# Where a decoder's self-attention stage loads, stores and copies: four moves in its program order

**Profiler page.** The page is one execution under the profiler, slowest core; times in us unless marked ns, Lnnn a source line. Parts: engine busy times, 40 slices in busy tenths (PEclk is TensorE's granted clock), DMA queues, the critical chain, the costliest instruction groups (busy, mean ns, idle before and its releaser), DMA issues. The chain is left out here.

```text
span 1004.8 us, 16405 instructions
## 1 busy us (share of the span) xinstructions
PE 841.5 (84%) x5488; PEld 512.1 (51%) x5488; DVE 638.0 (63%) x1062; ACT 464.7 (46%) x645; POOL 510.1 (51%) x344
## 2 busy tenths in 40 slices
PE   4668888876579999999999999999999986189940
PEld 3445555544355555555555555555555434167730
DVE  1666768674438778787787877787877547212216
ACT  1454656552236465555555565646555412123210
POOL 4021211120046777768686867777686905614542
PEclk9979999998789999999999999999999998589985
DMA  6791040413331011110101010111101011123404
GB/s 212 184 204 34 15 116 5 115 36 104 86 110 53 29 51 43 35 52 26 52 26 52 26 52 26 52 37 41 52 26 42 1 43 34 50 72 90 132 22 125
DMA packets 77471, 64.47 MB, mean 64 GB/s; under 512 B 5047, under 2 KB 65583, under 8 KB 77309
## 3 DMA queue, kind: packets, MB, share of 16 engines
q1 hardware_dynamic: 71708, 56.86, 20.7%
q0 software_dynamic: 3040, 6.11, 1.9%
q10 hardware_dynamic: 2688, 1.05, 0.4%
HBM read 35.59 MB, written 27.90 MB: 63 GB/s over the span
## 5 line engine op out<-in xcount | busy, mean ns | idle before, releaser
L1182 POOL TENSOR_TENSOR psum<-psum,probsx 128x1024 f32<-128x1024 f32 (+1 forms) x128 | 313.5, 2450 | 11.1
L395 DVE TENSOR_REDUCE halves<-mx 128x2 f32<-128x668 f32 x256 | 212.4, 851 | 100.1 <-PE mx L361 97.5
L1296 ACT ACTIVATE probsx<-sc 128x1024 f32<-128x1024 f32 x192 | 196.5, 1025 | 60.5 <-PE sc L1234 50.9
L1243 PE MATMUL sc<-probsx,v 128*64 128x512 f32 x768 | 178.7, 600 | 2.1 <-ACT probsx L1296 1.3
L1182 POOL TENSOR_TENSOR psum<-probsx 128x1024 f32<-128x1024 f32 x32 | 76.6, 2395 | 118.9 <-ACT probsx L1296 118.9
L1334 DVE RECIPROCAL rdenx<-denx 128x512 f32<-128x512 f32 x32 | 107.3, 3353 | 30.1 <-ACT denx L1306 30.1
L508 POOL TENSOR_SCALAR_AFFINE_SELECT probs<-probs 128x256 f32<-128x256 f32 x64 | 26.3, 423 | 170.1 <-ACT probs L864 170.1
L1243 PEld LDWEIGHTS sc<-probsx,v 128*64 128x64 f32 x768 | 50.3, 136 | 109.0 <-issue 83.6
L361 PE MATMUL mx<-ks,qs 64*128 64x334 f32 x512 | 83.1, 342 | 4.8 <-ACTq L237 4.8
L1228 PE MATMUL sc<-qs,ks 64*128 64x512 f32 x384 | 86.4, 445 | 0.4 <-ACT probsx L1296 0.4
L1234 PE MATMUL sc<-shift,ones_r 64*128 64x512 f32 x384 | 76.5, 393 | 0.0
(11 more groups left out here) (229 smaller groups left out, 1407.9 us busy)
## 6 DMA issues: line engine op xcount, KB each, us to landing
v<-vals SPq DMA_DIRECT2D x32, 384.0 KB, 3.1
vals<-vout SPq DMA_DIRECT2D x20, 512.0 KB, 3.8
w<-wpair SPq DMA_DIRECT2D x30, 256.0 KB, 3.1
xslots<-empty SPq DMA_DIRECT2D x16, 325.0 KB
xe<-xslots SPq DMA_DIRECT2D x8, 325.0 KB, 3.1
yrows<-zero SPq DMA_DIRECT2D x4, 512.0 KB
wf<-in_L_ffn_c_fc SPq DMA_DIRECT2D x8, 256.0 KB, 3.4
wp<-in_L_ffn_c_proj SPq DMA_DIRECT2D x8, 256.0 KB, 3.8
```

What stands on the lines that cost most here:

```text
L395: self.maxed.done(dve.tensor_reduce(self.halves[:, k, t, :], self.mx[k][:, :, 0:HALF], AX_X, ALU.max, negate=True))
L1182: summed.done(pool.tensor_tensor(psum[s][0:n, :, :], probs[0:n, :, 0, :] if c == 1 else psum[s][0:n, :, :], probs[0:n, :, c, :], ALU.add))
L1243: last = pe.matmul(o_ps[h * DH:(h + 1) * DH, :], v[s][:, c, h * DH:(h + 1) * DH], probs[:, h, c, :], start=(c == 0), stop=(c == KC - 1))
L1296: expd.done(act.activation(probs[0:rows, :, c, :], sc[c % 2][0:rows, :, :], ACT.Exp, scale=CROSS_SCALE))
```

**Timings so far.**

| what | before |
|---|---|
| median of 3 runs | 1010.5 us (1007.84 to 1018.47) |
| the profiled execution's own time | 1006.58 us |
| its span | 1004.8 us |
| busy over the span | PE 84%, DVE 64%, POOL 51%, ACT 46% |
| PE busy and granted clock, 200 to 230 us | 18.82 of 30 us, 0.89 |
| PE busy and granted clock, 230 to 260 us | 21.14 of 30 us, 0.78 |
| PE busy and granted clock, 260 to 290 us | 18.90 of 30 us, 0.76 |
| PE busy and granted clock, 380 to 800 us | 418.76 of 420 us, 1.00 |

**Computes.**

```python
def self_attn(x, wq, wk_down, wv_down, wk_up, wv_up, wo):      # 8 heads, 2 KV groups, latent 32, T = 512
    q = x @ wq
    k = (x @ wk_down) @ wk_up
    v = (x @ wv_down) @ wv_up
    return softmax(causal(q @ k.T * 128 ** -0.5)) @ v @ wo

def cross_attn(ctx, latents, ln_m, ln_l, Wq, Wkv, Wout):        # 16 heads of 64
    lat = layer_norm(latents, ln_l)
    q = lat @ Wq
    k, v = split(concat([layer_norm(ctx, ln_m), lat]) @ Wkv)    # 154 + 512 keys
    return softmax(q @ k.T * 64 ** -0.5) @ v @ Wout

x = layernorm(x + self_attn(x))
x = layernorm(x + cross_attn(ctx, x))
x = layernorm(x + moe(x))                                       # 8 experts, top 2, capacity 640
```

**Change tried.**

- GpSimd's program issues the two loads of cross-attention's first pair weights (`w<-wpair`) behind step 7 of 16. They stood at the end of its program, behind step 15.
- SyncE's program stores the kept rows of a batch (`x1all<-x`) behind the five value chunks of that batch, and for the last batch behind the value tails. They stood in front.
- TensorE's and VectorE's output rows and their sum come in front of other tail work: in step 0 of a batch in front of `values_low` and of the fifth value chunk, and behind step 15 in front of that chunk, and of the queries and keys of the second cross pair.
- The copies of a key's high half into `k_one`, two for each group, are made by GpSimd out of `k_two`; ScalarE made them out of PSUM. A semaphore of their own (`k_copied`) tells TensorE of them, and VectorE's low half of the keys no longer waits for them.

```diff
@@ -451,7 +451,8 @@
         x_high = Count(m.sem("x_high"), 1, 0)
-        k_high = Count(m.sem("k_high"), 3, 0)
+        k_high = Count(m.sem("k_high"), 1, 0)
+        k_copied = Count(m.sem("k_copied"), 2, 0)
         q_high = Count(m.sem("q_high"), 1, 0)
@@ -509,21 +510,35 @@
 
+            def copy_keys(g):
+
+                k_high.now(pool, g, 1)
+                for h in range(2):
+                    rows = slice(2 * DL * h, 2 * DL * h + DL)
+                    k_copied.done(pool.tensor_copy(k_one[rows, g % KVS, :], k_two[rows, g % KVS, :]))
+                    k_copied.now(pool, g, h + 1)
+
             context(0)
             inputs(1)
+            pool.wait_ge(zeroed, 6)
+            copy_keys(0)
             for p in range(N):
...
                 select(p)
+                if r % 2 == 0 and p // 2 + 1 < B * KVS:
+                    selected.now(pool, p, SU)
+                    copy_keys(p // 2 + 1)
                 if r == 2 and b and b < B:
...
                     inputs(b + 2)
+                if p + 1 == N // 2:
+                    pool.wait_ge(stored, 16 * SETUP_STORES)
+                    for s in range(2):
+                        load_pair_weights(pool, C, s, s, C["w_first"])
             pool.memset(X.nmax[:], 0.0).then_inc(X.zeroed, 1)
             pool.memset(f(X.ones_r[:]), 1.0).then_inc(X.zeroed, 1)
-            pool.wait_ge(stored, 16 * SETUP_STORES)
-            for s in range(2):
-                load_pair_weights(pool, C, s, s, C["w_first"])
 
@@ -543,19 +558,22 @@
             for b in range(B):
-                x1_done.now(sp, b, NT)
-                sp.dma_start(C["x1all"][:, b, :, :], x1[:]).then_inc(x1_kept.sem, 16)
                 for c in range(FULL):
...
                                  vout[:, n % VOUTS, :].rearrange("p (s c) -> p s c", s=PAIRS)).then_inc(v_kept[n % VOUTS], 16)
+                if b + 1 < B:
+                    x1_done.now(sp, b, NT)
+                    sp.dma_start(C["x1all"][:, b, :, :], x1[:]).then_inc(x1_kept.sem, 16)
             n = B * FULL
...
                              ).then_inc(v_kept[n % VOUTS], 16)
+            x1_done.now(sp, B - 1, NT)
+            sp.dma_start(C["x1all"][:, B - 1, :, :], x1[:]).then_inc(x1_kept.sem, 16)
 
@@ -652,7 +670,7 @@
                     row_in.now(pe, p, 2)
-                    k_high.now(pe, p // 2, 3)
+                    k_copied.now(pe, p // 2, 2)
                     if p:
@@ -665,6 +683,8 @@
                             y_done.now(pe, b - 1, 1)
+                            if b >= 2:
+                                v_out.now(pe, b - 2, 2 * FULL)
                         elif r == 1:
@@ -704,8 +724,8 @@
                 exp_done.now(pe, min((b + 1) * PB, N - 1), 2)
-                if b:
-                    v_out.now(pe, b - 1, 2 * FULL)
+                if b == B - 1:
+                    v_out.now(pe, b - 1, 2 * V_AT[1])
                 oT_done.now(pe, KVS * b + 1, 1)
@@ -717,6 +737,8 @@
                 lat_done.now(pe, b, NT)
+                if b == B - 1:
+                    v_out.now(pe, b - 1, 2 * FULL)
                 for t in range(NT):
@@ -761,11 +783,12 @@
                     max_row(p + 1)
+                    if b:
+                        output_rows(b - 1)
                     values_low(b)
                     if b >= 2:
+                        y_done.now(pe, b - 1, 1)
                         project_values(b - 2, range(V_AT[1], FULL), p)
-                    if b:
-                        output_rows(b - 1)
                 elif r == 1:
@@ -805,12 +828,13 @@
                 step(p)
-            project_values(B - 2, range(V_AT[1], FULL), N)
+            output_rows(B - 1)
             X.q_low.now(pe, 0, 1)
...
             X.keys(pe, C, 1, 1)
-            output_rows(B - 1)
+            y_done.now(pe, B - 1, 1)
+            project_values(B - 2, range(V_AT[1], FULL), N)
             X.q_low.now(pe, 1, 1)
@@ -837,9 +861,6 @@
                 k_high.done(act.activation(k_two[:, g % KVS, :], k_ps, ACT.Copy))
-                for h in range(2):
-                    rows = slice(2 * DL * h, 2 * DL * h + DL)
-                    k_high.done(act.activation(k_one[rows, g % KVS, :], k_ps[rows, :], ACT.Copy))
 
@@ -946,8 +967,8 @@
                 step(p)
+            X.high(act, 1, 1)
             values_out(B - 2, range(V_AT[1], FULL))
-            X.high(act, 1, 1)
             inputs_high(B - 1)
@@ -969,7 +990,7 @@
             def keys(g):
-                k_high.now(dve, g, 3)
+                k_high.now(dve, g, 1)
                 for h in range(2):
@@ -1066,9 +1087,10 @@
                     keys(p // 2 + 1)
+                    if b:
+                        sum_rows(b - 1)
                     values_low(b)
                     if b:
-                        sum_rows(b - 1)
                         moments(b - 1)
@@ -1100,8 +1122,8 @@
                 step(p)
+            sum_rows(B - 1)
             X.low(dve, 1, 1)
-            sum_rows(B - 1)
             moments(B - 1)
...
             inputs(B - 1)
```

**Outcome.** The kernel now needs 3.1% less time.

The changed kernel takes 979.24 us (median of 4 runs, 978.01 to 982.88) against 1010.18 us (median of 4 runs, 1007.84 to 1018.47): a ratio of 0.9685, with a 95% interval of 0.9625 to 0.9746.

What follows compares the result with a forecast made beforehand. TensorE has most work, but a serial chain with idle gaps sets the end of self-attention, and cross-attention starts earlier by what it loses. Gains of 8 + 7 + 0 + 4 = 19 us give 991.5 us, range 985 to 998 us.

Steps and rivals of the forecast that it cites:

- Output rows in front: Behind step 15: VectorE's sum comes earlier, but low keys then stand before the moments; zero gain, within 1 us.
- Early weight load: Behind step 15: removes an unhidden 6.7 us TensorE wait and 1.3 us of slowdown behind it; together 8 us.
- Store of the kept rows last: Behind step 15: ends ScalarE's 7.0 us buffer wait, TensorE's 6.3 us, about 2 us slowed matmuls; net 7 us.
- Key copies on GpSimd: All steps: ScalarE sheds copies, VectorE's 4.3 us wait goes, TensorE waits less for VectorE's maxima; 4 us.
- The forecast's rival: Every step and last norm chain: late GpSimd copies or slowed VectorE cost 20 us, leaving 1012 us; no separate chance given.

**Why the prediction was wrong.**

It forecast 991.5 us, within 985 to 998 us, and the kernel took 979.24 us, 31 us less than before. The direction was right. The main cause is that three stretches got shorter: from the first exponentials of step 8 to those of step 15 it took 86.29 us and takes 77.19 us; from there to the first cross queries it took 8.44 us and takes 1.69 us, as the wait for the weight load is gone; and from the joined maxima of the first cross pair to the first matmul of cross-attention it took 16.98 us and takes 9.75 us, as ScalarE's wait for a free value buffer is gone. With one part taken back at a time the kernel lost 5.1 us (key copies), 5.8 us (output rows), 4.8 us (store of the kept rows) and 5.8 us (weight loads). The second and third stretch were forecast, the first only for the key copies: of its 9.1 us, 7.2 us went when the output rows alone were put back, and 2.0 us when the key copies were.

**Output rows in front, forecast 0 within 1 us: this step failed.** It was worked out for the tail behind step 15 alone. There it nearly holds: the low keys of the second cross pair now stand between the sum and the moments, as forecast, from the first cross queries to the moments it is 15.65 us with the new order and 15.71 us with the old one, and the whole tail is 1.1 us longer with the old one. But the same order also acts in step 0 of each batch, which the forecast did not cost. In steps 8 and 12 the output rows used to wait for ScalarE to evict the fifth value chunk of the batch before last; the sum, the moments and, behind them on VectorE, the maxima of the next step came 2.9 to 3.3 us later, and TensorE waited 2.72 us for those maxima where it now waits 0.60 us. Behind that wait its 117 matmuls of step 9 took 12.08 us at a granted clock of 0.89, and now take 10.71 us at 1.00. The output rows first in the steps, alone on the kernel before, made it 5.1 us faster (1003.56 against 1008.66 us) and steps 8 to 15 7.0 us shorter.

**Early weight load, forecast 8 us: the mechanism and nearly the size hold.** TensorE's wait of 6.7 us for the weights is gone. With the loads put back behind step 15 the kernel took 986.04 us, 5.8 us more, and its tail, from step 15 to the first matmul of cross-attention, 8.3 us more; 1.6 us of that is from slower matmuls: the 98 from step 15's exponentials to the output rows took 12.55 us, and without the wait 10.90 us. Behind the wait matmuls of 512 columns were 0.42 us apart at a granted clock of 0.50, and without the wait 0.23 us. The Trainium skill says the same of TensorE's clock (TensorE: Matmul & The Clock Gate, HAM oscillation — how this bites in real kernels): waits for transfers between bursts of matmuls make the next burst start at the half clock. The trace agrees, with 0.42 us against 0.23 us from one matmul to the next.

**Store of the kept rows last, forecast 7 us net: it holds in its stretch.** ScalarE's 6.96 us for a free value buffer and TensorE's 6.27 us for ScalarE came back with the store put back in front, and the stretch up to cross-attention grew by 7.1 us; the kernel as a whole lost 4.8 us (985.07 us).

**Key copies on GpSimd, forecast 4 us over all steps: the size came near, at 5.1 us, but not by the path that was forecast.** VectorE's wait ahead of the low keys fell from 4.5 to 0.3 us between 110 and 210 us, as forecast. The gain was to reach TensorE as a shorter wait for VectorE's row maxima, and it did not: between 100 and 300 us this wait was 9.3 us before, 9.2 us with the copies moved and the output rows in their old place, 2.2 us with the rows moved and the copies in theirs, and 5.0 us with both moved. So the shorter wait for maxima is the rows' doing. What the copies shortened, in the same window, is TensorE's wait for the value chunks that ScalarE evicts, 4.2 us with the copies on ScalarE and 2.1 us without them, and a wait of 1.7 us for VectorE's sum, which is gone. That 4 and 5.1 us lie so close is in part luck. The forecast's rival, copies that come late or slow VectorE, did not show: a copy takes 604 ns on GpSimd, and VectorE's subtraction next to it takes 690 ns with either. The Trainium skill warns that GpSimd and VectorE share a read port, so that moving work between these two may not help (Perfetto Trace Analysis, Optimizing Scalar/DVE Operations). Here the work came from ScalarE, and the trace shows no lengthening of that subtraction.

**What stays open.** The four losses add up to 21.5 us, and the kernels differ by 28.9 us in the set in which they were timed together (980.23 and 1009.13 us). The traces place more of it. From step 8 to the first matmul of cross-attention the changed kernel, run again, takes 24.8 us less than the kernel before (77.22 + 45.52 against 86.29 + 61.26 us), and there the parts put back cost 8.3 us (weight loads), 8.3 us (output rows, 7.2 in the steps and 1.1 in the tail), 6.9 us (store) and 2.0 us (copies), 25.5 us in all. Some 4 us are not placed; 3 of them lie between the traced executions (1006.58 and 980.83 us) and the medians.

Two of the four losses are smaller than their stretches by something that their edits don't explain. From its first matmul of cross-attention to the end the kernel with the weight loads back took 719.2 us, and that with the output rows back 719.4 us; in the other six traces it was 721.4 to 722.6 us, with the same program from there on. To the last matmul of the weighted values, which in the kernel before ends at about 802 us, the eight traces agree (517.9 to 518.3 us). Behind it, from 530 to 562 us after the first matmul, the granted clock was 1.00 in those two and 0.89 to 0.95 in the six; why is open. Whether two parts bring more together than one by one was not tried outside the steps.

**What to carry to other kernels.**

When a change moves one piece of a program that is unrolled into many places, cost it in each place: the output rows were worth about 1 us in the tail that the profile pointed to, and 7 us in the steps in front of it. Follow a wait past the engine that has it: here TensorE's wait for an evicted chunk, ahead of the output rows, held back VectorE's sum, moments and maxima by some 3 us, and TensorE then waited 2.72 us for the maxima. A store that can be issued only late belongs behind the stores that free buffers: in front of them it cost ScalarE 6.96 us.

**What the runs showed of the hardware.**

GpSimd copied 32 x 512 fp32r elements within SBUF in 604 ns, next to ScalarE's 581 ns out of PSUM, with no change in VectorE's 690 ns for a subtraction beside it. Two traces of one program differed by 2.5 us between steps 4 and 8; TensorE's granted clock was 0.86 and 0.89 in two of these steps in one trace and 1.00 in both in the other. Behind cross-attention, traces whose granted clock stayed at 1.00 from 530 to 562 us after its first matmul took some 2 to 3 us less from that matmul to the end (719.2 and 719.4 us) than those where it was 0.89 to 0.95 (721.4 to 722.6 us).
